# First stage of a graph network kernel: the token bias as two rows of one fp32r product, long vector operations in pieces, scatters written out

## What was changed

`b_lin` is loaded twice, and as columns with a copy 32 columns on; the row of biases is held as rows 0 and 32 of a 33-row fp32r tile (rounded value and what rounding left), and one fp32r product with 33 rows of ones adds both. The long product is done in three pieces and the first sum in two. VectorE does five of the additions between its counts, GpSimd 13. The mask and the second table of tiles trade places, and TensorE makes the second table after the last tile. Scatters read their positions and records in place, are written out singly (180, 172 and 40 of them) and are waited for once at their end. `FR` is fp32r.

```diff
@@ -44,7 +44,6 @@
...
 RW = 2 + 2 * H1
-SEND = 14
 LEVEL = 2
...
@@ -54,8 +53,7 @@
...
-SENT_BY_SCORES, SENT_BY_SLICES, SENT_BY_MESSAGES = (0, 13), (13, 25), (25, EC // SEND)
-assert EC % SEND == 0
+SENT_BY_SCORES, SENT_BY_SLICES, SENT_BY_MESSAGES = (0, 180), (180, 352), (352, EC)
 assert NT % U == 0 and EC % 28 == 0 and EREST < EC
...
@@ -153,38 +151,22 @@
...
-    def __init__(self, k, sb, sem):
+    def __init__(self, k, sem):
         self.k = k
-        self.place, self.pair = sb("place", [P, 2, SEND], I32), sb("pair", [P, 2, SEND, 2], I32)
-        self.placed, self.scattering, self.sent = sem("send_placed"), sem("scattering"), [sem("sent0"), sem("sent1")]
+        self.scattering, self.sent = sem("scattering"), sem("sent")
...
-    nc, k, placed, sent = sender.k.nc, sender.k, sender.placed, sender.sent
-    place, pair = sender.place, sender.pair
-    pairs, odd = divmod(last - first, 2)
-
-    def group(c, s, g):
-
-        pool.wait_ge(sent[s], 16 * SEND * g)
-        nc.gpsimd.tensor_copy(place[:, s, :], k.pos_i[:, bass.ts(c, SEND)]).then_inc(placed, 1)
-        nc.gpsimd.tensor_copy(pair[:, s, :, :].rearrange("p j c -> p (j c)"),
-                              k.edge_rec[:, bass.ts(c, 2 * SEND)]).then_inc(placed, 1)
-        pool.wait_ge(placed, 4 * g + (2 * s + 2))
-        pool.sem_inc(sender.scattering, 1)
-        for j in range(SEND):
-            nc.gpsimd.indirect_dma_start(
-                table[0:EP, :], bass.IndirectOffsetOnAxis(ap=place[:, s, j:j + 1], axis=0),
-                pair[:, s, j, :], None).then_inc(sent[s], 16)
-
-    with pool.Fori(0, pairs) as g:
-        for s in range(2):
-            group(2 * g + (first + s), s, g)
-    if odd:
-        group(last - 1, 0, pairs)
-    pool.wait_ge(sent[0], 16 * SEND * (pairs + odd))
-    pool.wait_ge(sent[1], 16 * SEND * pairs)
+    nc, k = sender.k.nc, sender.k
+
+    for c in range(first, last):
+        if c == first:
+            pool.sem_inc(sender.scattering, 1)
+        nc.gpsimd.indirect_dma_start(
+            table[0:EP, :], bass.IndirectOffsetOnAxis(ap=k.pos_i[:, c:c + 1], axis=0),
+            k.edge_rec[:, 2 * c:2 * c + 2], None).then_inc(sender.sent, 16)
+    pool.wait_ge(sender.sent, 16 * (last - first))
...
@@ -416,7 +398,9 @@
...
     SHARE, ROOM = EC // 4, EC + 1
-    EARLY = 12
+    EARLY = 13
+    BETWEEN = {b: EARLY + b // 5 for b in range(4, NT, 5)}
+    FR = mybir.dt.float32r
     with ctx:
...
@@ -425,8 +409,10 @@
...
         w_all = sb("w_all", [P, KC, C])
-        bias_row = sb("bias_row", [1, C])
-        bias_col = sb("bias_col", [P, KC])
+        LOW_ROW = 32
+        bias_two, ones_two = sb("bias_two", [LOW_ROW + 1, C], FR), sb("ones_two", [LOW_ROW + 1, P], FR)
+        b_two, bias_cols = sb("b_two", [P, KC, LOW_ROW + 1]), sb("bias_cols", [P, KC, LOW_ROW + 1])
+        bias_high, bias_split, bias_cleared = sem("bias_high"), sem("bias_split"), sem("bias_cleared")
         st, mv = sb("st", [P, NT * 6]), sb("mv", [P, 5, NT])
...
@@ -445,6 +431,7 @@
...
         el = sb("el", [P, EC * H1])
+        raw, high = (el[0:LOW_ROW + 1, n * C:(n + 1) * C] for n in range(2))
         member, rank = (a[:].rearrange("p (b j) -> p b j", j=ROOM) for a in (first_space, second_space))
...
@@ -461,7 +448,7 @@
...
         chosen = first_space[:, EC * RW:EC * RW + 2 * PICK * WIDE].rearrange("p (s n h a) -> p s n h a", s=2, n=PICK, h=H1)
-        sender = Sender(k, sb, sem)
+        sender = Sender(k, sem)
...
@@ -489,7 +476,8 @@
...
                     (b_col[:], t["b_lin_cols"]), (att[:], chunks(t["attn_cols"])),
-                    (w_all[:, :, 0:D], chunks(t["w_lin"])), (bias_row[:, 0:D], row(t["b_lin"]))])
+                    (w_all[:, :, 0:D], chunks(t["w_lin"])), (raw[0:1, 0:D], row(t["b_lin"])),
+                    (raw[LOW_ROW:, 0:D], row(t["b_lin"])), (b_two[:], t["b_lin_two"])])
                 sp.wait_ge(low_kept, 1)
...
@@ -519,6 +507,8 @@
...
             def _(pool):
+                nc.gpsimd.memset(bias_cols[:], 0.0).then_inc(bias_cleared, 1)
+                nc.gpsimd.memset(bias_two[:].bitcast(F32), 0.0).then_inc(bias_cleared, 1)
                 nc.gpsimd.memset(k.el_er[:, NT * 2 * H1:], 0.0).then_inc(padded, 1)
...
@@ -563,11 +553,15 @@
...
                 step(nc.vector.tensor_tensor(member[:, 1:, 0], off[:, 1:], past[:, 0:NT - 1], ALU.subtract))
+                dve.wait_ge(bias_high, 1)
+                nc.vector.tensor_tensor(bias_two[LOW_ROW:, :], raw[LOW_ROW:, :], high[LOW_ROW:, :],
+                                        ALU.subtract).then_inc(bias_split, 1)
                 step(nc.vector.tensor_tensor_scan(second_space[:], k.ones_e[:, 0:1].to_broadcast([P, NT * ROOM]),
                                                   first_space[:], 0.0, ALU.mult, ALU.add))
-                step(nc.vector.tensor_tensor(rank[:, :, 1:], rank[:, :, 1:], member[:, :, 1:], ALU.mult))
-                for h in (12, 6, 3):
-                    step(nc.vector.tensor_tensor(rank[:, 0:h, 1:], rank[:, 0:h, 1:], rank[:, h:2 * h, 1:], ALU.add))
+                for a, b in ((0, 8), (8, 16), (16, NT)):
+                    step(nc.vector.tensor_tensor(rank[:, a:b, 1:], rank[:, a:b, 1:], member[:, a:b, 1:], ALU.mult))
+                for a, b, h in ((0, 6, 12), (6, 12, 12), (0, 6, 6), (0, 3, 3)):
+                    step(nc.vector.tensor_tensor(rank[:, a:b, 1:], rank[:, a:b, 1:], rank[:, h + a:h + b, 1:], ALU.add))
                 for b in (1, 2):
...
@@ -575,20 +569,22 @@
...
-                step(nc.vector.tensor_scalar(bkt_i[:], k.dst_i[:], 7, None, ALU.arith_shift_right))
-                step(nc.vector.tensor_copy(bkt[:], bkt_i[:]))
-                for b in range(NT):
-                    step(nc.vector.tensor_scalar(junk[:], bkt[:], float(b), 0.0, ALU.is_equal, ALU.add,
-                                                 accum_out=counts[:, 0, b:b + 1]))
-                dve.sem_inc(counted, 1)
-                rec3 = rec.rearrange("p (j c) -> p j c", c=RW)
-                dve.wait_ge(added, EARLY)
-
                 def add_linear(first, past):
...
                         nc.vector.tensor_tensor(xsl, xsl, linear[:, i % 4, :], ALU.add).then_inc(added, 1)
+
+                step(nc.vector.tensor_scalar(bkt_i[:], k.dst_i[:], 7, None, ALU.arith_shift_right))
+                step(nc.vector.tensor_copy(bkt[:], bkt_i[:]))
+                dve.wait_ge(added, EARLY)
+                for b in range(NT):
+                    step(nc.vector.tensor_scalar(junk[:], bkt[:], float(b), 0.0, ALU.is_equal, ALU.add,
+                                                 accum_out=counts[:, 0, b:b + 1]))
+                    if b in BETWEEN:
+                        add_linear(BETWEEN[b], BETWEEN[b] + 1)
+                dve.sem_inc(counted, 1)
+                rec3 = rec.rearrange("p (j c) -> p j c", c=RW)
...
@@ -619,25 +615,22 @@
...
-                add_linear(EARLY, 15)
+                add_linear(18, 20)
                 nc.vector.tensor_copy(rec3[:, :, 0], k.src_i[:]).then_inc(rec_ready, 1)
...
                 count_tiles(0)
-                add_linear(15, 17)
-                mark_grid(0)
-                add_linear(17, 18)
-                fill_tables(0, k.base_dst, k.start_dst, k.tile_dst)
-                add_linear(18, 20)
-                count_tiles(1)
-                add_linear(20, 21)
-                mark_grid(1)
-                add_linear(21, 22)
-                fill_tables(1, k.base_src, k.start_src, k.tile_src)
                 step(nc.vector.tensor_scalar(bkt_i[:], k.src_i[:], 8, None, ALU.arith_shift_right))
                 step(nc.vector.tensor_copy(high_f[:], bkt_i[:]))
-                add_linear(22, NT)
+                add_linear(20, 22)
+                mark_grid(0)
+                add_linear(22, 23)
+                fill_tables(0, k.base_dst, k.start_dst, k.tile_dst)
+                add_linear(23, NT)
+                count_tiles(1)
                 step(nc.vector.tensor_tensor(mask, k.iota[:, 0:NA].unsqueeze(1).to_broadcast([P, EC, NA]),
                                              high_f[:].unsqueeze(2).to_broadcast([P, EC, NA]), ALU.is_equal))
+                mark_grid(1)
+                fill_tables(1, k.base_src, k.start_src, k.tile_src)
                 dve.wait_ge(left, NT)
...
@@ -741,12 +734,19 @@
...
                 nc.scalar.copy(fused_t[:], k.ps[:, 0:KC, 0:D]).then_inc(copied, 1)
-                nc.scalar.copy(bias_col[:], k.ps[:, 5:5 + KC, 0]).then_inc(copied, 1)
+                act.wait_ge(bias_cleared, 2)
+                for column in (0, LOW_ROW):
+                    last = nc.scalar.copy(bias_cols[:, :, column], k.ps[:, 5:5 + KC, 0])
+                last.then_inc(copied, 1)
                 nc.scalar.copy(w_all[:, :, D:2 * D], k.ps[:, 2:2 + KC, 0:D]).then_inc(copied, 1)
-                nc.scalar.copy(bias_row[:, D:2 * D], k.ps[0:1, 4, 0:D]).then_inc(copied, 1)
+                nc.scalar.copy(raw[:, D:2 * D], k.ps[0:LOW_ROW + 1, 4, 0:D]).then_inc(copied, 1)
```

(48 more changed lines are left out.)

## The program it belongs to

```python
h = layernorm(x) @ W_lin + b_lin            # kept, added to x
feat = (h @ W_gat).reshape(N, 8, 32)
el = sum(feat * attn_l, -1); er = sum(feat * attn_r, -1)
e = leaky_relu(el[src] + er[dst], 0.2)      # softmax over the edges of each dst
out = segment_sum(feat[src] * a, dst)
...
# second graph layer: sums over the edges of each src
msgs = silu(concat(x[row], x[col]) @ W1.T + b1) @ W2.T + b2
agg = segment_sum(msgs, row)
```

## Baseline

| | |
|---|---|
| median of 3 runs | 2360.08 us |
| profiled execution: time, span | 2359.1 us, 2357.3 us |
| busy over the whole span: PE, DVE, ACT, POOL | 1825.2, 1659.9, 611.7, 1473.0 us |
| busy from 45 to 90 us: PE, DVE, POOL; granted clock | 40.65, 44.65, 38.06 of 45 us; 0.88 |
| busy from 90 to 130 us: PE, DVE, POOL; granted clock | 40.00, 20.36, 23.96 of 40 us; 1.00 |
| busy from 130 to 180 us: PE, DVE, POOL; granted clock | 40.49, 18.54, 38.62 of 50 us; 0.61 |
| busy from 180 to 371 us: PE, DVE, POOL; granted clock | 122.52, 173.22, 146.38 of 191 us; 0.86 |
| DVE scan of 9825 elements, product of 9800, the three sums that follow | 20.6, 10.7, 10.3 us |
| DVE mask of one-hot columns (128x5096) | 5.5 us |
| 392 scatters | 1.09 us each, from 103.9 to 1237 us |
| last scatter of the first stage issued; store of the records issued; next stage's first work | 374.5; 370.9; 388.6 us |
| one addition of GpSimd: shortest, longest | 0.73, 14.75 us |
| gap between scatters: in a group, between groups | 0.30, 1.16 us |
| second stage with scatters: VectorE's end, last scatter's end, next stage's first work | 1170.2, 1175.1, 1182.1 us |

### Its profile

The page is one execution under the profiler, slowest core; times in us unless marked ns, Lnnn a source line. Parts: engine busy times, 40 slices in busy tenths (PEclk is TensorE's granted clock), DMA queues, the critical chain, the costliest instruction groups (busy, mean ns, idle before and its releaser), DMA issues. The chain is left out here.

```text
span 2357.3 us, 43513 instructions
## 1 busy us (share of the span) xinstructions
PE 1825.2 (77%) x10673; PEld 1408.1 (60%) x10674; DVE 1659.9 (70%) x3778; ACT 611.7 (26%) x1217; POOL 1473.0 (62%) x1509
## 2 busy tenths in 40 slices
PE   4988842988889886597886888888876996449993
PEld 2447742666666664365645666666664775339993
DVE  6838895888888887875446767777666666686764
ACT  3320000222212221242012333333331221207661
POOL 1777775777777775877766777777772112117771
PEclk8969975888887886798988999999997998569997
DMA  3002203444444445000023444444442000332235
GB/s 113 30 23 96 89 6 98 115 112 112 112 113 112 113 112 90 5 1 1 1 63 87 106 105 105 105 105 106 104 101 51 1 0 0 125 106 81 85 87 188
DMA packets 218696, 186.67 MB, mean 79 GB/s; under 512 B 152955, under 2 KB 182909, under 8 KB 218368
## 3 DMA queue, kind: packets, MB, share of 16 engines
q0 software_dynamic: 58624, 126.32, 19.7%
q1 hardware_dynamic: 156858, 56.29, 9.7%
q10 hardware_dynamic: 3142, 3.20, 0.4%
HBM read 159.96 MB, written 25.70 MB: 79 GB/s over the span
## 5 line engine op out<-in xcount | busy, mean ns | idle before, releaser
L177 POOL DMA_INDIRECT tab_rec_src<-p_pair,p_place x392 | 426.0, 1087 | 137.8 <-issue 114.8
L966 POOL DMA_INDIRECT p_rows<-tab_gat_rows,p_rec x416 | 393.3, 946 | 145.0 <-issue 125.5
L1683 POOL DMA_INDIRECT p_rows<-tab_msg_rows,p_rec x416 | 397.0, 954 | 137.4 <-issue 125.8
L1145 PE MATMUL banks<-p_msg,p_hot 128*128 128x264 f32 x832 | 301.8, 506 | 6.9 <-DVE large L1031 6.9
L1814 PE MATMUL banks<-large,p_hot_t 128*128 x832 | 208.9, 394 | 91.3 <-DVE p_msg L1721 90.4
L1814 PEld LDWEIGHTS banks<-large,p_hot_t 128*128 128x128 f32 x832 | 150.9, 191 | 148.4 <-issue 131.7
L1721 DVE TENSOR_TENSOR p_msg<-banks,p_rows 128x512 f32<-128x512 f32 x208 | 143.0, 689 | 130.6 <-DMA p_rows<-tab_msg_rows,p_rec 127.8
L1145 PEld LDWEIGHTS banks<-p_msg,p_hot 128*128 128x128 f32 x832 | 177.4, 243 | 93.4 <-DVE large L1031 61.1
L1824 PE MATMUL banks<-p_msg,p_hot 128*128 128x257 f32 x832 | 199.4, 382 | 3.1 <-ACT p_msg L1789 3.1
L1031 DVE TENSOR_TENSOR large<-large,banks 128x264 f32 x416 | 177.7, 427 | 29.1 <-DVE large L1031 1.7
L1732 DVE TENSOR_TENSOR large<-large,banks 128x257 f32 x416 | 174.2, 419 | 29.7 <-issue 15.2
(11 more groups left out here) (484 smaller groups left out, 3951.3 us busy)
## 6 DMA issues: line engine op xcount, KB each, us to landing
p_low<-tab_low_rows SPq DMA_DIRECT2D x14, 896.0 KB
p_rec<-tab_rec_gat SPq DMA_DIRECT2D x416, 9.0 KB
p_rows<-tab_gat_rows,p_rec POOLq DMA_INDIRECT x416, 2.8
p_rec<-tab_rec_src SPq DMA_DIRECT2D x416, 1.0 KB
p_rows<-tab_msg_rows,p_rec POOLq DMA_INDIRECT x416, 2.8
tab_rec_src<-p_pair,p_place POOLq DMA_INDIRECT x392
p_w_l<-in_e_w SPq DMA_DIRECT2D x8, 512.0 KB, 7.3
p_w<-in_e_w SPq DMA_DIRECT2D x8, 512.0 KB
```

Source lines behind the costliest of these rows:

```text
L177: nc.gpsimd.indirect_dma_start(table[0:EP, :], bass.IndirectOffsetOnAxis(ap=place[:, s, j:j + 1], axis=0), pair[:, s, j, :], None).then_in ...
L966: nc.gpsimd.indirect_dma_start(rows[:, s, :], None, t["gat_rows"][:, :], bass.IndirectOffsetOnAxis(ap=rec[:, s, 0:1], axis=0)).then_inc(ro ...
L1145: nc.tensor.matmul(k.ps[:, PRODUCTS + n, 0:W], hot[:, c * BATCH + n, :], msg[:, c, n, :], start=True, stop=True).then_inc(multiplied, 1)
L1683: nc.gpsimd.indirect_dma_start(rows[:, s, :], None, t["msg_rows"][:, :], bass.IndirectOffsetOnAxis(ap=rec[:, s, 0:1], axis=0)).then_inc(ro ...
```

## On the chip

Run time went down by 0.8%.

| | before | after |
|---|---|---|
| median | 2359.91 us (4 runs) | 2342.61 us (4 runs, 2340.74 to 2343.72) |
| ratio, 95% interval | | 0.992 (0.9907 to 0.9933) |
| profiled execution: span | 2357.3 us | 2341.0 us |
| first product to last tile's end | 45.8 to 170.5 us | 48.2 to 137.6 us |
| TensorE's mean granted clock in that stretch | 0.84 | 0.97 |

The account below looks back on a forecast made before the run. The prediction took TensorE to bound the kernel where the change acts, and VectorE to bound the stage after 180 us. It summed 25 + 5 - 1.5 - 6 + 4 to about 27 us less: 2333 us, range 2316 to 2349.

Parts of the forecast that it names:

- The fp32r bias product takes some 25 us off TensorE, all on the path.: First stage's token tiles: bias product falls from 41.6 us in all to 0.6 us per tile, some 25 us less.
- Pieces and additions in between give 5 us.: Token tiles: GpSimd's additions slip between VectorE's shorter operations; most of the 14.5 us waiting goes, counted as 5 us.
- First tile 1.5 us later, 6 us more behind the last tile.: Bias split and two loads delay the first tile 1.5 us; second table and mask after the last product cost 6 us.
- In the first stage the scatters stay just hidden behind the store.: First stage's end: GpSimd's scatter chain shrinks by some 10 us, starts earlier and stays hidden behind the store of the records.
- The two later stages give 4 us.: Both later stages: cheaper scatters give 4 us together; in the second, GpSimd ends 5 us behind VectorE.
- The strongest way to the other side: All three stages: code fetches make 392 scatters 0.3 us dearer each, GpSimd ends last, 2370 us; chance of slower 0.05.

Follow-up runs that it names:

- six moved: Changed kernel with 174, 172 and 46 scatters in the three stages instead of 180, 172 and 40: 2343.54 us, ratio 0.9924.
- bias alone, 11 groups: Kernel before with the bias product changed and 11, 13 and 4 groups of scatters instead of 13, 12 and 3: 2373.48 us (one run).

## Afterwards

### Why the prediction held in direction and range, and where its sum went wrong

The prediction was 2333 us, range 2316 to 2349, about 27 us less; measured were 2342.6 us, 17.3 less.

**The main cause.** The first stage ends when both its store of the records and GpSimd's 180 scatters are through, and the change moved both: the store was issued at 347.6 us instead of 370.9, and the last scatter ended at 363.6 us instead of 375.5. The later of the two ends, GpSimd's, set the gain, 17.1 us at the start of the next stage (371.5 against 388.6 us), not the 23.3 us of the store. Neither part does it alone. The bias product alone moved the store by 21.4 us but the next stage by 1.6 and the whole by 2.6 us, which is not clear of noise, because the scatters ended at 378.8 us; with 28 scatters taken out of the first stage of that same kernel the next stage started at 360.3 us instead of 387.0. The written-out scatters alone moved the next stage by 3.9 us and gained 8.8 us in the whole. Both, without the new order of VectorE, moved it by 16.5 us and gained 16.9 us (2343.9 against 2360.8 us), more than the 11.4 of the two apart.

**"The fp32r bias product takes some 25 us off TensorE, all on the path."** The mechanism was right and the size near: the products took 19.2 us instead of 41.6, and with one fp32 row put back the store came 15.7 us later and the whole took 9.8 us more; added to the kernel before by itself it brought the store 21.4 us earlier. All on the path it was only up to the store.

**"Pieces and additions in between give 5 us."** Bias product and pieces together were to shorten the token loop by 30 us, and it became 35.3 us shorter (89.3 against 124.7). Part of that was luck: TensorE's mean granted clock over the loop was 0.97 instead of 0.84, for which the prediction had no term, and why it was higher is open. With one fp32 row put back the loop took 105.3 us at a clock of 0.96, so 16.0 of the 35.3 us are the bias product's at an equal clock. The rest is new order and clock, not told apart: with VectorE's old order the loop took 98.7 us at 0.90, 9.4 us longer, the stretch behind it 7.5 us less, the store came 0.6 us later and the whole took 1.3 us more. Both of these are inside the noise, as three traces with the same work up to the store issued it at 346.1, 347.6 and 349.3 us. The wait that was to go did not: ScalarE's copies waited 18.5 us for GpSimd's additions instead of 14.5. In another trace of the same loop, with a clock of 0.82 instead of 0.97 from 48 to 90 us, all 56.0 us of their waiting were for TensorE, so the additions limit only where TensorE is fast. The undivided scan of 20.6 us held one addition for 14.8 us in both kernels. With the scatters in groups the new order matters in another way: it lets them begin earlier (97.6 us with the new order and grouped scatters, 103.8 us with the bias product alone), and those two kernels are 7.7 us apart (2350.5 and 2358.2).

**"First tile 1.5 us later, 6 us more behind the last tile."** 2.4 and 7.9 us (20.1 against 12.2 us from last tile to first look). Up to the first look the terms sum to 22.5 us less; 25.0 were measured, a near hit in which a longer gain in the loop and larger costs around it offset each other.

**"In the first stage the scatters stay just hidden behind the store."** This is the step that failed. The chain of scatters was to shrink by 10 us and shrank by 4.9, from 271.6 to 266.7 us. The copies between groups did go: twelve gaps of 1.16 us became gaps of 0.30 us, 10.3 us, and two scatters with their gaps went too, 2.8 us. Two things that the prediction's sum put at nothing took 8.2 us back. One gap, behind the 113th scatter, grew from 2.2 to 5.7 us:

```profile
256.91 1.48 POOL L166 DMA_INDIRECT tab_rec_src<-edge_rec,pos_i  x1 [0.30 <-issue]
...
264.07 0.97 POOL L166 DMA_INDIRECT tab_rec_src<-edge_rec,pos_i  x1 [5.69 <-issue]
```

All six kernels with written-out scatters have it at that place, 3.0 to 5.7 us long; why is open. And the mean scatter rose from 1.12 to 1.15 us, 4.7 us over 180 of them. This is not the writing out by itself: written out alone, at the old pace of the rest, the chain took 261.8 us, 9.8 less, as forecast; with the fast bias product added it took 263.0 us, and with the new order 266.7. 38 of the 180 scatters took 1.3 us or more, against 34 of 182 before. Scatters stand while VectorE holds them up, as one timeline of the kernel after shows:

```profile
344.04 3.43 DVE L724 TENSOR_TENSOR p_first_space<-p_second_space 128x3136 f32<-128x3136 f32 x1
344.15 4.15 POOL L166 DMA_INDIRECT tab_rec_src<-edge_rec,pos_i  x1 [0.30 <-issue]
347.57 0.35 SPq L505 DMA_DIRECT2D tab_rec_gat<-p_first_space  x1
348.61 0.96 POOL L166 DMA_INDIRECT tab_rec_src<-edge_rec,pos_i  x1 [0.30 <-issue]
```

A scatter takes 4.15 us beside VectorE's operation with two operands, ending 0.8 us behind it, and the next one 0.96 us. The Trainium skill, page "SBUF — State Buffer", section "SBUF: two separate sides", says that VectorE and GpSimd share one pair of ports as an exclusive lock, which an operation of VectorE with two inputs in SBUF holds for the whole instruction against one of GpSimd that reads SBUF. The trace agrees, with 4.15 against 0.96 us.

So GpSimd ended 16 us after the store was issued, where the store by itself would have let the next stage start after 11 us (357.1 us in the run with 160 scatters in the first stage). The rule behind the word "hidden" was wrong too: the 17.6 us from store to next stage in the kernel before were read as the store's, and 7 of them belonged to the scatters beside it. Their data landed with the store's, at 381.6 and 381.2 us, and GpSimd then spent 5.8 us in a drain, the instruction with which it ends the stage, before the barrier let the others go on. Against those 17.6 us the loss in the kernel after was 6 us (371.5 against 365.2 us).

**"The two later stages give 4 us."** They gave 3.9 and 1.8 us. Not foreseen were the 832 gathers of the graph layers, 7 ns dearer each, 2.9 us per layer, which took that back. The kernel with grouped scatters has them at 0.946 us again, so they come with the writing out; why is open. The account closes: of the 26.5 us that the terms sum to, 5.4 were lost at the end of the first stage (17.1 instead of 22.5) and 5.8 in the gathers, 1.7 more were won in the later stages, which leaves 17.0; the spans differ by 16.3 and the medians by 17.3 us.

**The strongest way to the other side** was GpSimd as the last engine, by scatters dearer by 0.3 us. GpSimd was the last engine, but the gap between scatters stayed 0.30 us at all places but one (the 5.7 us above) and one scatter's median rose by 9 ns only (958 to 967). The loss was 6 us, not the gain and more.

### What to carry to other kernels

At a stage's end look for every engine's own last work, not only for the one whose chain is being shortened: here taking 21 us off the longest chain brought 1.6 us at the start of the next stage, as another one ended in almost the same place. Where two chains end close together, test the second one by moving some of its work out of the stage, and read the start of the next stage in the trace. A gap at a stage's end that is read off one trace belongs to whatever finished last in that trace, and can shrink by itself once something else does. Count in it what an engine still does behind its last piece of work: GpSimd's drain of 5 to 6 us is free only where it ends beside something longer. And where TensorE bounds a stretch, read its granted clock before a shorter time is put down to fewer instructions.

### What the hardware showed beyond that

A scatter's row in a timeline ends before the engine is through with it, in two steps. Start of the second stage in ten traces (us; "lands" is when the last scatter's data has arrived and its semaphore is raised, the last two numbers count from the store's issue and from that landing):

| kernel | store issued | last scatter ends, lands | next stage | after store, after landing |
|---|---|---|---|---|
| before | 370.9 | 375.5, 381.6 | 388.6 | 17.6, 7.0 |
| fp32 row put back | 363.3 | 369.1, 374.3 | 381.0 | 17.8, 6.7 |
| six moved | 349.3 | 357.7, 361.0 | 367.2 | 17.9, 6.2 |
| after | 347.6 | 363.6, 364.7 | 371.5 | 23.9, 6.7 |
| old order of VectorE | 348.1 | 364.2, 365.3 | 372.1 | 23.9, 6.7 |
| grouped scatters | 344.7 | 370.3, 371.4 | 378.4 | 33.7, 7.0 |
| bias product alone | 349.5 | 378.8, 380.0 | 387.0 | 37.5, 7.0 |
| scatters alone | 373.7 | 365.4, 366.5 | 384.7 | 10.9, 18.1 |
| bias alone, 11 groups | 349.3 | 335.4, 336.6 | 360.3 | 11.0, 23.7 |
| 160 scatters | 346.1 | 328.5, 329.6 | 357.1 | 11.0, 27.4 |

In the last three all scatters had landed 7 us or more before the store was issued, and the next stage starts 1.2 us after the store has landed (9.8 us after its issue). In the other seven it starts 6.2 to 7.0 us after the last scatter has landed. Most of that is one instruction of GpSimd that the timelines leave out, a drain at the end of the stage: it starts 0.2 us after the landing and takes 5.0 to 5.8 us. In the last three it takes 3.5 to 5.5 us too, but ends 11 us or more before the store lands, so it costs nothing there. What it waits for the traces don't show.

The landing is the other step. In seven traces it comes 1.2 us after the scatter's row ends. In the kernel before, with the fp32 row put back and with six scatters moved, the last scatters ran while the store was moving, and the last one landed 6.1, 5.2 and 3.3 us after its row ended, 0.4 to 1.1 us after the store itself. The Trainium skill, page "Perfetto Trace Analysis", section "DMA Instruction — SWDGE (GPSIMD)", states that such a transfer's row ends when its descriptors are made, not when the data has moved. The trace agrees, with 1.2 to 6.1 us from the row's end to the landing.
